# Turning the last chunk of a state-space scan in a decoder layer early, and cutting side work into pieces

**Profile.** The page is one execution under the profiler, slowest core; times in us unless marked ns, Lnnn a source line. Parts: engine busy times, 40 slices in busy tenths (PEclk is TensorE's granted clock), DMA queues, the critical chain, the costliest instruction groups (busy, mean ns, idle before and its releaser), DMA issues.

```text
span 77.4 us, 1637 instructions; the slowest of 8 cores (76.7 to 77.6 us)
## 1 busy us (share of the span) xinstructions
PE 66.9 (86%) x588; PEld 49.4 (64%) x588; DVE 55.1 (71%) x88; ACT 56.5 (73%) x122; POOL 41.5 (54%) x73
## 2 busy tenths in 40 slices
PE   3999969998999999999799999999898959798500
PEld 3998724474675478798579878897786834243300
DVE  1010894766593799999999999996999717856360
ACT  1546575489978599999999559999998414973910
POOL 5100586037994734954579999998589900010000
PEclk9999999999999999999999999999999999999985
DMA  0899999601599993000000000000000000000001
GB/s 1 199 254 197 212 176 376 256 21 30 79 306 263 321 290 147 1 0 0 8 4 0 13 0 0 0 0 0 8 0 0 0 0 0 0 0 0 0 0 68
DMA packets 3063, 6.24 MB, mean 81 GB/s; under 512 B 480, under 2 KB 1776, under 8 KB 2928
## 3 DMA queue, kind: packets, MB, share of 16 engines
q1 hardware_dynamic: 2768, 5.97, 28.0%
q10 hardware_dynamic: 288, 0.18, 0.8%
HBM read 6.01 MB, written 0.14 MB: 80 GB/s over the span
## 4 chain that ended last, share of the span: by engine, by line
PE 57%; ACT 22%; DVE 11%; issue 4%; POOL 3%; DVEq 0%; ACTq 0%; POOLq 0%
PE psum L460 18%; ACT decay L791 9%; PE psum L331 6%; PE psum L523 5%; PE psum L339 4%; POOL conv L931 3%; PE psum L348 3%; DVE h L1146 2%; PE psum L403 2%; PE psum L571 2%; DVE hmax L1209 2%; ACT L889 2%; PE psum L358 1%; PE psum L543 1%; PE psum L427 1%
## 5 line engine op out<-in xcount | busy, mean ns | idle before, releaser
L1146 DVE TENSOR_TENSOR_SCAN h<-decay,psum 128x512 f32<-128x512 f32 x31 | 35.9, 1204 | 4.1 <-PE psum L460 4.1
L969 POOL TENSOR_TENSOR hc<-h,Cb 128x256 f32<-128x256 f32 x31 | 22.4, 729 | 8.9 <-DVE h L1146 7.0
L791 ACT ACTIVATE decay<-dt,negA 128x255 f32<-128x255 f32 x64 | 27.1, 504 | 0.0
L460 PE MATMUL psum<-diag_B,uT 64*128 64x128 f32 x256 | 23.9, 292 | 1.9 <-DVE h L1146 0.4
L460 PEld LDWEIGHTS psum<-diag_B,uT 64*128 64x128 f32 x256 | 18.4, 187 | 6.5 <-issue 3.9
L523 PE MATMUL psum<-ident,hc 64*128 64x64 f32 x128 | 7.8, 229 | 0.0
L523 PEld LDWEIGHTS psum<-ident,hc 64*128 64x128 f32 x128 | 6.2, 142 | 1.3 <-issue 0.3
L1054 DVE SCALAR_TENSOR_TENSOR conv<-psum,vec,conv 128x255 f32<-128x255 f32 (+2 forms) x9 | 4.2, 481 | 2.8 <-ACT conv L695 2.6
L536 PE MATMUL psum<-ones,identb 128*128 128x512 bf16 x26 | 6.1, 379 | 0.0
L331 PE MATMUL psum<-ones 128*128 128x128 f32 x20 | 4.6, 429 | 1.2 <-DVE ones L1046 1.2
L331 PEld LDWEIGHTS psum<-ones 128*128 128x128 f32 x20 | 4.3, 331 | 1.2 <-DVE ones L1046 1.2
(11 more groups left out here) (137 smaller groups left out, 101.8 us busy)
## 6 DMA issues: line engine op xcount, KB each, us to landing
w1f<-in_w SPq DMA_DIRECT2D x2, 512.0 KB, 9.5
w2f<-in_w SPq DMA_DIRECT2D x1, 1024.0 KB, 11.9
Cb<-c_rows SPq DMA_DIRECT2D x1, 768.0 KB, 8.1
wing<-in_wing SPq DMA_DIRECT2D x1, 512.0 KB, 10.1
win<-in_win SPq DMA_DIRECT2D x3, 128.0 KB, 4.2
woutT<-in_woutT SPq DMA_DIRECT2D x1, 384.0 KB, 12.0
xT<-in_xT SPq DMA_DIRECT2D x1, 256.0 KB, 3.9
wx<-in_wx SPq DMA_DIRECT2D x1, 256.0 KB, 6.7
```

The costliest lines, as they stand in the source:

```text
L460: return lambda half: nc.tensor.matmul(terms[:, :, half * M + r * HALF:half * M + (r + 1) * HALF], uT[rows, c, half, :], diag_B[rows, half ...
L791: a = nc.scalar.activation(decay[:, step % DECAY_RING, j, 1:T], dt[:, c, 1:T], ACT.Exp, scale=negA[:, i:i + 1])
L969: nc.gpsimd.tensor_tensor(hc[:, step % HC_RING, :, :], h[:, step % H_RING, :, M:T], Cb[:, n:n + 2, :], ALU.mult).then_inc(hc_ready, 1)
L1146: nc.vector.tensor_tensor_scan(h[:, step % H_RING, :, :].rearrange("p j t -> p (j t)"), decay[:, step % DECAY_RING, :, :].rearrange("p j t ...
```

**Old kernel.**

| what | value |
|---|---|
| time, median of 3 runs | 79.75 us (79.55 to 82.05) |
| time of the profiled execution | 79.38 us |
| its span, slowest core | 77.6 us |
| busy: PE, DVE, ACT, POOL | 66.9, 55.1, 56.5, 41.5 us |
| 31 full scans (L1146) | 35.9 us busy, 1204 ns mean, 4.1 us idle before them, ended by PE |
| input terms (L460), 256 matmuls | 23.9 us busy, 1.9 us idle before them |
| first scan starts, last scan ends | 20.55 and 61.33 us |
| reciprocal that quantizing of h waits for ends | 70.59 us |
| output computed | 75.45 us |

**Reference program.**

```python
x = layernorm(x + mamba(x))            # x (4, 256, 256), DI = 512 channels, N = 16 states
x = layernorm(x + xattn(x, ctx))
x = layernorm(x + ffn(x))

def mamba(x):
    hs, gate = split(x @ Win.T)        # hs: causal conv of 4 taps, then silu
    dt_in, Bm, Cm = split(hs @ Wx.T)   # 128, 16, 16 columns
    dt = softplus(dt_in @ Wdt.T + bdt)
    h = exp(A * dt) * h + dt * Bm * hs      # a scan over time, per channel and state
    y = sum_n(h * Cm) + hs * D
    return (y * silu(gate)) @ Wout.T

def xattn(x, ctx):                     # softmax((ctx Wq.T + bq)(ctx Wk.T + bk).T)
    return x @ attention.T

def bitlinear(x, w):                   # ffn = bitlinear(silu(bitlinear(x, W1)), W2)
    xq = round(x * 127 / absmax(x))    # per token
    wq = clip(round(w / mean(abs(w))), -1, 1)
    return xq @ wq.T * scales
```

**Modification.** The change has four parts.

1. Last chunk. The products of steps 0 to 29 are still summed with tokens on the partitions. After step 29 ScalarE copies the last chunk of y to SBUF and TensorE turns it into rows of channels in the bank yT3. Steps 30 and 31 are summed into that bank by products with the identity. The last quarter of the gate is projected with channels on partitions, and one VectorE instruction gates the result into zT. The transpose and the copy behind the gate are gone; `acc_v` moves behind the last sum.
2. Side work. The gate projection becomes four pieces, the query/key and energy products two each, and nearly all side work takes later slots; the first transposes of u, B's transpose and C's rows are reordered at the start. The zeroing of the prefix moves from the rows of B and C into a second identity.
3. Weights. GpSimd clips and rounds half of w2 after the scan; ScalarE takes the signs of w1 behind its last decays and of the other half of w2 behind silu.
4. Tail. q is quantized, transposed and read in two pieces, and the up product goes over k outside; h is quantized in three pieces (256 and 384 columns on VectorE, 384 on ScalarE) in place of two (640 and 384).

```diff
-H_BLOCKS = [(0, 5), (5, 8)]
+H_PARTS = [(0, 2), (2, 5), (5, 8)]
+H_ORDER = (0, 2, 1)
...
-Y_SLOTS = [7, 8, 9, 10, 11, 11, 12, 12, 16, ...
+Y_SLOTS = [9, 9, 10, 10, 11, 11, 12, 12, 16, ...
-PE_AT = {"acc": STEPS + 1, "uT1": 2, "gate": {3: 0, 4: 1}, "qk": 7, "energy": 9, "wsum1": 10, "uT2": 14,
-         "wsum2": 17, "attT": {19: 0, 20: 1}, "add_x": 22, "zT": {22: 0, 24: 1, 30: 2}, "add_z": {24: 0, 26: 1, 32: 2}, "wg": 26}
-ACT_AT = {"uT1": 3, "gate": 5, "w1_abs": 7, "qk": 8, "uT2": 15, "zT": {22: 0, 24: 1, 31: 2}, "ex": 13, "attT": 20,
-          "w2_abs": {12: 0, 16: 1}, "w1_sign": {21: 0, 26: 1}, "wg": 27}
-POOL_AT = {"u3": 6, "diag_srec": 14, "G": 20, "w1_scale": {13: 0, 15: 1, 17: 2, 18: 3}, "w2_scale": {24: 0, 26: 1, 28: 2}}
+PE_AT = {"acc": STEPS + 1, "uT1": 4, "gate": {5: 0, 6: 1, 7: 2, 8: 3}, "qk": {9: 0, 10: 1}, "energy": {12: 0, 13: 1},
+         "wsum1": 11, "uT2": 15, "wsum2": 18, "attT": {19: 0, 20: 1}, "add_x": 22, "zT": {23: 0, 24: 1, 30: 2},
+         "add_z": {25: 0, 28: 1, 32: 2}, "wg": 29}
+ACT_AT = {"uT1": 5, "gate": 9, "w1_abs": 7, "qk": 11, "uT2": 18, "zT": {24: 0, 25: 1}, "ex": 16, "attT": 21,
+          "w2_abs": {13: 0, 16: 1}}
+POOL_AT = {"u12": 5, "u3": 6, "diag_srec": 18, "G": 25, "w1_scale": {14: 0, 15: 1, 17: 2, 19: 3}, "w2_scale": {22: 0}}
+ROW_STEPS = range(STEPS - 2, STEPS)
-FILL = {"first": 4, "acc": 10, "up": 12}
+FILL = {"first": 4, "acc": 9, "up": 11}
...
+                    if step in ROW_STEPS:
+                        mm = nc.tensor.matmul(bank("yT3")[:, 0:M], ident[:, :], hc[:, step % HC_RING, j, :], start=False,
+                                              stop=last, skip_group_check=True)
+                        if last:
+                            mm.then_inc(full("yT3"), 1)
+                        continue
...
+            def y_channels():
+                pe.wait_ge(y_tokens_ready, 1)
+                wait_free(pe, "yT3")
+                nc.tensor.matmul(bank("yT3")[:, 0:M], y_tokens[:, :, :].rearrange("p r d -> p (r d)"), ident[:, :], start=True,
+                                 stop=False, skip_group_check=True)
...
-            for i in range(DC - 2, DC):
-                bc_input(i)
+            bc_input(2)
             for c in range(DC):
                 dt_proj(c)
+            bc_input(3)
+            u_transpose(0)
             bc_transpose()
-            u_transpose(0)
...
-                if s == PE_AT["acc"]:
-                    acc_vG()
-                    acc_v()
                 for step in Y_AT[s]:
                     ...
                     sum_y(step)
-            z_transpose(DC - 1)
+                if s == PE_AT["acc"]:
+                    acc_vG()
+                    y_channels()
+            acc_v()
             acc_last_z()
...
+            def copy_y():
+                for r in range(2):
+                    act.wait_ge(y_summed[r], ROW_STEPS[0])
+                nc.scalar.copy(y_tokens[:, :, :], psum[:, 4:6, (DC - 1) * HALF:DC * HALF]).then_inc(y_tokens_ready, 1)
...
+            read_wg()
+            read_z(2)
+            sign_weights(0, 0)
+            read_vT()
+            copy_y()
+            sign_weights(0, 1)
             nc.scalar.preload_act_table_set("abs_reciprocal_sqrt_and_small")
-            read_vT()
-            sign_weights(1, 0)
-            read_z(DC - 1)
             square_acc()
             second_rstd()
             nc.scalar.preload_act_table_set("silu_and_others")
-            sign_weights(1, 1)
-            for half in range(2):
-                up_silu(half)
-            scale_h()
-            read_q2()
+            for i in range(UP_PIECES):
+                up_silu(i)
+            sign_weights(1, 0)
+            scale_h(H_ON_ACT)
+            read_q2(H_ON_ACT)
...
+            def round_w2():
+                for i in range(SCALE_PIECES // 2, SCALE_PIECES):
+                    pool.wait_ge(wscaled_ready[1], i + 1)
+                w = w2f[:, FK * H // 2:]
+                nc.gpsimd.tensor_scalar(w, w, ROUND - 1.0, ROUND + 1.0, ALU.max, ALU.min).then_inc(w2_clipped, 1)
+                pool.wait_ge(w2_clipped, 1)
+                nc.gpsimd.tensor_scalar(w2q[:, :, :].rearrange("p k h -> p (k h)")[:, FK * H // 2:], w, ROUND, 1.0, ALU.subtract,
+                                        ALU.mult).then_inc(w2q_ready, 1)
...
+            def apply_last_gate():
+                wait_full(dve, "yT3")
+                nc.vector.scalar_tensor_tensor(out=zT[:, DC - 1, :], in0=bank("yT3")[:, 0:M], scalar=0.5, in1=g2[:, DI - P:DI],
+                                               op0=ALU.mult, op1=ALU.mult).then_inc(read("yT3"), 1)
...
-            apply_gate(DC - 1)
+            apply_last_gate()
             second_norm()
             quantize_x()
-            read_q()
+            for k in range(HK):
+                read_q(k)
+            scale_of_up()
             scale_x()
...
             scales_of_h()
-            scale_h()
-            read_q2()
+            for part in range(H_ON_ACT):
+                scale_h(part)
+            for part in range(H_ON_ACT):
+                read_q2(part)
             ffn_out()
```

More of the change, by code:

```diff
@@ L42 @@
 ROUND = 1.5 * 2.0 ** 23
[L44 removed]
+H_PARTS = [(0, 2), (2, 5), (5, 8)]
+H_ORDER = (0, 2, 1)
+H_ON_ACT = 2
+UP_PIECES = 2
 OFFSET = 2.0 ** 14
@@ L67 @@
     ["proj2", "uT0", "q2T0"],
-    ["proj3", "dt3", "q2T1"],
-    ["dt1"],
-    ["bcR"],
+    ["proj3", "dt3", "q2T2"],
+    ["dt1", "q2T1"],
+    ["bcR", "qT1"],
     ["dt0", "gate", "energy", "wsum2", "vT", "acc1"],
-    ["dt2", "uT1", "qk", "wsum1", "uT2", "attT", "zT0", "zT1", "wg", "zT2", "zT3", "qT", "down"],
+    ["dt2", "uT1", "qk", "wsum1", "uT2", "attT", "zT0", "zT1", "wg", "zT2", "yT3", "qT0", "down"],
 ]
@@ L341, in proj, with gate @@
                 mm.then_inc(full(name), 1)
-            def gate(k):
-                if k == 0:
+            def gate(i):
+                if i == 0:
                     pe.wait_ge(ld["wing"], 16)
                     wait_free(pe, "gate")
-                mm = nc.tensor.matmul(bank("gate"), xT[:, k, M:T], wing[:, k, :], start=(k == 0), stop=(k == HK - 1))
-                if k == HK - 1:
+                if i < 2:
+                    span = slice(*GATE_SPANS[0])
+                    nc.tensor.matmul(bank("gate")[:, span], xT[:, i, M:T], wing[:, i, span], start=(i == 0),
+                                     stop=(i == HK - 1), skip_group_check=True)
+                elif i == 2:
+                    span = slice(*GATE_SPANS[1])
+                    for k in range(HK):
+                        nc.tensor.matmul(bank("gate")[:, span], xT[:, k, M:T], wing[:, k, span], start=(k == 0),
+                                         stop=(k == HK - 1), skip_group_check=True)
+                else:
+                    for k in range(HK):
+                        mm = nc.tensor.matmul(bank("gate")[:, DI - P:DI], wing[:, k, DI - P:DI], xT[:, k, M:T],
+                                              start=(k == 0), stop=(k == HK - 1), skip_group_check=True)
                     mm.then_inc(full("gate"), 1)
@@ L379, in bc_transpose, with query_key, energy @@
                 mm.then_inc(full("bcT"), 1)
[L381 to L396, removed]
+            def query_key(i):
+                if i == 0:
+                    pe.wait_ge(ld["ctxT"], 16)
+                    pe.wait_ge(ld["wqk"], 16)
+                    wait_free(pe, "qk")
+                mm = nc.tensor.matmul(bank("qk")[:, i * H:(i + 1) * H], wqk[:, i, :], ctxT[:, :], start=True, stop=True)
+                if i == 1:
+                    mm.then_inc(full("qk"), 1)
+            def energy(t):
+                if t == 0:
+                    wait_read(pe, "qk")
+                    wait_free(pe, "energy")
+                mm = nc.tensor.matmul(bank("energy")[:, t * H:(t + 1) * H], qk[:, 0, t * P:(t + 1) * P], qk[:, 1, :],
+                                      start=True, stop=True)
+                if t == HK - 1:
+                    mm.then_inc(full("energy"), 1)
             def dt_proj(c):
@@ L517, in sum_y @@
                 for j in range(2):
-                    last = n + j == N - 1
+                    last = n + j == N - 1 or (step, j) == (ROW_STEPS[0] - 1, 1)
                     if step == STEPS - 1:
                         pe.wait_ge(last_hc_ready[j], 1)
+                    if step in ROW_STEPS:
[4 more added lines that the diff above has]
+                        continue
                     for r in range(2):
@@ L535, in fill @@
                 for _ in range(FILL[task]):
-                    nc.tensor.matmul(bank("uT1" if task == "first" else "q2T1"), identb[:, :], ones[:, :].bitcast(BF16), start=True, stop=True)
+                    nc.tensor.matmul(bank("uT1" if task == "first" else "q2T2"), identb[:, :], ones[:, :].bitcast(BF16), start=True, stop=True)
             def acc_vG():
@@ L582, in acc_last_z, with q_transpose @@
                                      skip_group_check=True).then_inc(acc_ready, 1)
```

(84 more changed lines are left out.)

151 lines of the change are left out of this document (71 added, 80 removed).

**After the run.** Run time went up by 10.1%.

The change makes the kernel slower. It took 87.92 us (median of 4 runs, 87.25 to 88.99) against 79.7 us before; the ratio is 1.101 with an interval of 1.092 to 1.110. The ratio leaves out the one slow execution of each kernel (88.99 and 82.05 us). Forecast were 77.1 us, faster.

A forecast was written before the change was run, and what follows sets the result against it. VectorE was taken as all but saturated from first to last scan, then one serial chain over all engines. Gains of 1.1 + 0.7 + 0.2 + 0.6 = 2.6 us lead from 79.75 to 77.1 us, range 75.9 to 78.6 us.

The forecast's parts named there:

- the term of the scan stage: Scan stage: moving the first transposes, gate projection and two products out of slots 2 to 4 and 26 gains 1.1 us.
- The 1.9 us of idle time of TensorE ahead of its input terms: Scan stage: TensorE's idle time, which the new order can use; it can't give back all 2.3 us of gaps.
- The last chunk gains 0.7 us: Gating to output product: 0.85 us of transpose, copy and handoffs go, acc_v takes back some 0.15; gain 0.7 us.
- Silu starts 0.2 us earlier: Feed-forward: the sign of w2 held silu up though the up product was there a little before; gain 0.2 us.
- The pieces at the end give 0.6 us: Quantizing h to the down product's end, 2.77 us: smaller first pieces start the down product earlier; gain 0.6 us.
- The strongest way to the other side: Side work in slots 9 to 13 starves the scan over 2 us, weight rounding delays norm or silu 1 us: 80.2 us.

**Why the prediction was wrong.**

**The main cause, which the prediction did not see: a reader and its writer were moved to neighbouring slots.** The step that failed is the term of the scan stage. The prediction counted which side tasks leave the slots with gaps, forecast 1.1 us of gain, and put the waits between the moved tasks at nothing; by the profile the stage became 8.20 us longer (48.98 us against 40.78). The change moves the reciprocal of the attention's softmax sums from slot 14 to 17 and the two diagonal matrices that GpSimd makes from it from slot 14 to 18, but TensorE still reads these diagonals in slot 19, for its transposes of the attention weights. With four PSUM banks for the input terms, TensorE may enter slot 19 as soon as the scan of step 15 is done, and it got through that slot's terms when the scan had just begun step 17. GpSimd makes the diagonals only behind its product of step 18. TensorE stood still for 3.75 us, its lead over the scan was gone, and the scan of step 19 waited 4.87 us. The kernel before, with only GpSimd's slot for the diagonals set from 14 to 18, took 88.1 us in place of 79.6 (single executions 85.9 to 88.62), close to the whole change (87.92); by the median of the eight cores' spans it accounts for 6.7 of 7.3 us. The changed kernel with five slots between the two took 82.07 us. The prediction could have found the danger in the kernel before: there the diagonals, made in slot 14, were done at 42.81 us and read at 42.99 us, with 0.18 us to spare.

The Trainium skill, page "PSUM — Partial Sum Buffer", section "Engine vs sequencer instructions", states that the queues of ScalarE, VectorE and GpSimd are strictly first in, first out, and that TensorE's matmuls start and complete in program order. The trace agrees: no input term of step 19 passed the waiting transposes in those 3.75 us.

**The wait was charged twice, the second time by the clock.** TensorE's granted clock, 2.4 GHz up to the standstill, fell to 1.2 GHz at 46.0 us, while TensorE still stood still, and rose again at about 56.3 us. The mean of 0.941 over 86.6 us, at two levels, says the same: (1 - 0.941) x 86.6 / 0.5 = 10.2 us. The scan follows TensorE there, so gaps of 1.67 and 1.11 us came behind the first. With 15 idle products put into the wait, which left it as long, the clock held and the kernel took 84.78 us: 3.1 us of the 8.2 us between the two medians are the clock's. With the diagonals in slot 16, which cut the standstill to 1.71 us, and the rounding of w2 on ScalarE, one core of an execution kept its clock and had a span of 78.3 us, while another with the same standstill fell to half and had 83.6 us, 4.3 us of the difference behind the fall. The changed kernel with the diagonals in slot 16 alone took 87.67 us: the shorter wait gained nothing that the times show while the clock still fell. The Trainium skill, page "TensorE: Matmul & The Clock Gate", section "Part 1: The HAM clock gate", has TensorE at 1.2 GHz when idle and at 2.4 GHz when kept busy. The fall in the trace agrees (1.2 GHz from 46.0 us), and so does the filled wait, with the granted clock at full through the scan stage. The way back agrees less: from 46.5 to 56 us TensorE was busy for 9.34 of 9.5 us, and all of it at 1.2 GHz.

**"The scan stage gains 1.1 us": the first gaps went, and the time was not kept.** That moving the first transposes and the gate away from slots 2 to 4 would close the gaps there was right: nine scans ran without one, and in the changed kernel step 13 began 37.25 - 20.28 = 16.97 us behind the first scan, where it was 38.72 - 20.55 = 18.17 us before. But TensorE's work is the same in sum. In the mended kernel (the changed kernel with the diagonals in slot 16, their reader in slot 21 and the rounding of w2 back on ScalarE; 81.06 us), at full clock, step 19 still began 0.7 us earlier, counted from the first scan, and the last scan ended 0.76 us later (41.54 against 40.78 us). The 1.9 us of idle time of TensorE ahead of its input terms, which the prediction wanted to turn into gain, were a ceiling, and it counted on over half of it without asking for the waits that the new slots bring. TensorE waits in the mended kernel 0.40 us for G, which GpSimd now makes at slot 25, and 0.38 and 0.33 us for ScalarE behind the attention; these last two may come from the move of the transposes to slots 21 and 22, which was not in the change, so the size of this loss is open by that much.

**"The last chunk gains 0.7 us": it gained nothing.** The transpose and the copy behind the gate did go: from the end of the gating to the output product there were 0.85 us before and 64.54 - 64.39 = 0.15 us in the mended kernel. But from the last scan's end to the output product it takes 2.20 us where it took 2.10. The prediction priced the part that was removed and not the one put in. The turning of the last chunk of y into rows of channels waits behind the product of v with G (1.10 us from 61.85 us), and the sums of the last two steps, now four full 128-row products with 128 columns, take 1.06 us; before, the last sums ended some 0.5 us behind the last product with C, now 1.35 us.

**"Silu starts 0.2 us earlier": over half of it, at a net cost of 1.0 us.** With the rounding of half of w2 on GpSimd silu came 0.13 us earlier. But the prediction had no term for the rounding that replaced it on GpSimd. Each of its two instructions took 3.66 us for 1024 columns, about 2.6 times as much per column as GpSimd's scaling of the weights (0.69 us for 512), and the floor of the maximum stood behind them in GpSimd's order: VectorE waited 1.39 us for it. With the rounding back on ScalarE the kernel with the five slots went from 82.07 to 81.06 us.

**"The pieces at the end give 0.6 us": the mechanism holds, the size is half.** From quantizing h to the residual sum the stage shrank by 0.3 us, from 2.89 us to 2.59 us in the changed kernel and 2.58 us in the mended one.

**The strongest way to the other side** was named in part. Its one half, the weight rounding delaying the norm or silu by 1 us, came near: the rounding delayed neither, but the maximum of h behind silu, by 1.39 us. Its other half, that the dense slots 9 to 13 starve the scan by over 2 us, did not come: the gaps from step 9 to 12 are 0.53, 0.35 and 0.26 us. Its 80.2 us lay far below the 87.92 us measured, as neither a wait between two side tasks nor the clock was in it.

In sum, of 8.2 us lost, 5.85 us came back with the distance between the diagonals and their reader, 1.0 us with the rounding, and 1.4 us remain (1.5 us against the kernel before on the same chip). By the spans of the profiled cores, the remainder is 0.8 us: 0.25 ahead of the first scan (within the 1 us by which cores of one execution differ there), 0.76 in the scan stage and 0.10 at the last chunk, less 0.31 at the end. The other part lies between the longest span and the time of an execution, which differ by 2.4 to 2.8 us in the four executions of the mended kernel and by 1.7 to 2.0 us in six of the seven of the kernel before on the same chip; why is open.

**What to carry to other kernels.**

When side work is moved between slots of a pipeline, list each writer and reader pair on different engines, and count the slots between them by the lead of the engine that reads. Here TensorE may enter a slot as soon as the scan of four steps earlier is done, and GpSimd works behind the scan: with one slot between the diagonals and their reader TensorE stood still for 3.75 us, with three for 1.71 us, with five not at all. A standstill of TensorE in the middle of a kernel can have a second price through its clock, here 3.1 us beside the gap of 3.57 us that was left with the clock kept up, so a wait that can't be removed is worth filling. A small instruction on the critical path, such as a floor of one column, should not stand behind long off-path work in the same engine's order: here that cost 1.39 us of waiting.

**What the runs showed that was not expected.**

- With the diagonals in slot 16 and the rounding on ScalarE, a standstill of TensorE of only 1.71 us let the clock fall on seven of eight cores in one execution, for different times, and not on the eighth (spans of 78.3 to 83.6 us, mean clocks of 0.989 to 0.927).
- Once down, the clock did not come back when the work did: in the changed kernel TensorE was busy for 9.34 of the 9.5 us from 46.5 to 56 us, all at 1.2 GHz.
- The clock can also fall without a standstill: in the kernel before with only GpSimd's diagonals moved to slot 18, one core of eight was at 1.2 GHz from 21.4 to 28 us, where TensorE shows no idle time. Two early scans of that core waited about 3.1 us longer; the cause is open.
- GpSimd's two-operation rounding with two constants took 3.66 us for 128x1024, and its scaling by a column of the tile 0.69 us for 128x512. What makes the difference, the constants, the operations (maximum and minimum, subtract and multiply) or the size, was not tried.
- Idle products of 3.41 us in TensorE's wait made the kernel 3.1 us faster.
